# Expert tiles of two halves with an expert each, 36 in place of 39, and a second weight copy by VectorE

### Which function is being tuned?

```python
def _moe(x, router_w, w1, b1, w2, b2, gamma, beta):   # 4096 rows of 128, 8 experts, 2 of them per row
    logits = x_flat @ router_w
    gate_vals, gate_idx = jax.lax.top_k(logits, TOP_K)
    gate_w = jax.nn.softmax(gate_vals, axis=-1)
    gates = jnp.zeros_like(logits).at[jnp.arange(N)[:, None], gate_idx].set(gate_w)
    h = gelu(jnp.einsum('nd,edf->enf', x_flat, w1) + b1[:, None, :])        # hidden width 512
    out = jnp.einsum('enf,efd->end', h, w2) + b2[:, None, :]
    res = x_flat[None, :, :] + out
    ...                                                                     # mean and variance of each row
    normed = (res - mu) * jax.lax.rsqrt(var + LN_EPS)
    expert_out = normed * gamma[:, None, :] + beta[:, None, :]
    y = jnp.einsum('end,ne->nd', expert_out, gates)
```

### What was edited?

Halves with an expert each.

An expert's share is now rounded up to 128 slots. A tile still has 256 slots in two halves, but each half looks up its own expert, so 36 tiles always suffice. The first product, Gelu, the bias and the scaling are done by half: eight first products of 128 columns in place of four of 256, eight Gelu instructions in place of four, two bias additions in place of one. ScalarE still copies the first weights of the first half's expert into `w1s`; VectorE copies those of the second half's expert into `xnT`, a tile that is idle in this stage. The last batches of stores and of roots are cut anew.

```diff
-MTILES = (TILES * P * TOPK + E * (MW - 1)) // MW
+HALVES = (TILES * P * TOPK + E * (P - 1)) // P
+MTILES = (HALVES + MQ - 1) // MQ
 SLOTS = MTILES * MW
 SCOLS = SLOTS // P
 RING = 16
 TB = 8
 MIDDLE = TILES * P // 2
-BATCHES = [(j, 4) for j in range(0, MTILES - 3, 4)] + [(MTILES - 3, 2), (MTILES - 1, 1)]
+BATCHES = [(j, 4) for j in range(0, MTILES - 4, 4)] + [(MTILES - 4, 2), (MTILES - 2, 1), (MTILES - 1, 1)]
+ROOTS = [(j, 4) for j in range(0, MTILES - 4, 4)] + [(MTILES - 4, 2), (MTILES - 2, 2)]
+ROOT_OF = {j + i: b for b, (j, n) in enumerate(ROOTS) for i in range(n)}
...
             def shift(j):
 
-                e = pool.value_load(eid[0:1, j:j + 1], min_val=0, max_val=E - 1)
+                es = [pool.value_load(eid[0:1, MQ * j + q:MQ * j + q + 1], min_val=0, max_val=E - 1) for q in range(MQ)]
                 pool.wait_ge(s_xT_tr, j + 1)
-                rows = xt(j)
-                pool.tensor_tensor(rows, rows, eb2[:, bass.ds(e, 1), :].broadcast_to([P, MQ, D]), ALU.add).then_inc(s_xb_ready, 1)
+                for q in range(MQ):
+                    rows = xt(j)[:, q:q + 1, :]
+                    last = pool.tensor_tensor(rows, rows, eb2[:, bass.ds(es[q], 1), :], ALU.add)
+                last.then_inc(s_xb_ready, 1)
...
                 pe.wait_ge(s_w1s_ready, j + 1)
+                pe.wait_ge(s_w1x_ready, j + 1)
                 for h in range(2):
                     i = 2 * j + h
                     if i > 1:
                         pe.wait_ge(s_hid_ready, i - 1)
                     for c in range(2):
                         f = P * (2 * h + c)
-                        last = mm(bank[h][:, MW * c:MW * c + MW], w1s[:, j % 2, f:f + P], xT[:, j % 2, :], start=True, stop=True)
+                        for q, w in enumerate((w1s, xnT)):
+                            last = mm(bank[h][:, MW * c + P * q:MW * c + P * q + P], w[:, j % 2, f:f + P], xT[:, j % 2, P * q:P * q + P],
+                                      start=True, stop=True)
                     last.then_inc(s_hid_done, 1)
...
             def hidden(j):
 
-                e = act.value_load(eid[0:1, j:j + 1], min_val=0, max_val=E - 1)
+                es = [act.value_load(eid[0:1, MQ * j + q:MQ * j + q + 1], min_val=0, max_val=E - 1) for q in range(MQ)]
                 if j > 1:
                     act.wait_ge(s_o_done, j - 1)
                 for h in range(2):
                     i = 2 * j + h
                     act.wait_ge(s_hid_done, i + 1)
                     for c in range(2):
-                        last = nc.scalar.activation(hT[:, j % 2, 2 * h + c, :], bank[h][:, MW * c:MW * c + MW], ACT.Gelu,
-                                                    bias=b1_sb[:, bass.ds(e, 1), 2 * h + c])
+                        for q in range(MQ):
+                            last = nc.scalar.activation(hT[:, j % 2, 2 * h + c, P * q:P * q + P], bank[h][:, MW * c + P * q:MW * c + P * q + P],
+                                                        ACT.Gelu, bias=b1_sb[:, bass.ds(es[q], 1), 2 * h + c])
                     last.then_inc(s_hid_ready, 1)
...
-            chain.mark(v.tensor_scalar(counts[:, 0, :].bitcast(I32), upto[:, TILES - 1, :], float(MW - 1), None, ALU.add))
-            chain.wait()
-            chain.mark(v.tensor_scalar(counts[:, 1, :].bitcast(I32), counts[:, 0, :].bitcast(I32), -MW, None, ALU.bitwise_and))
+            chain.mark(v.tensor_scalar(counts[:, 0, :].bitcast(I32), upto[:, TILES - 1, :], float(P - 1), None, ALU.add))
+            chain.wait()
+            chain.mark(v.tensor_scalar(counts[:, 1, :].bitcast(I32), counts[:, 0, :].bitcast(I32), -P, None, ALU.bitwise_and))
...
+            def weights(j):
+
+                e = dve.value_load(eid[0:1, MQ * j + 1:MQ * j + 2], min_val=0, max_val=E - 1)
+                if j > 1:
+                    dve.wait_ge(s_hid_done, 2 * j - 2)
+                v.tensor_copy(xnT[:, j % 2, :], w1_sb[:, bass.ds(e, 1), :].rearrange("p a f -> p (a f)")).then_inc(s_w1x_ready, 1)
...
             dve.wait_ge(s_w_in, 16 * 12)
             dve.wait_ge(s_eid_ready, 1)
             dve.wait_ge(s_ebet_ready, 1)
+            weights(0)
+            weights(1)
             for j in range(MTILES):
+                if j + 2 < MTILES:
+                    weights(j + 2)
                 residual(j)
                 if not j:
                     responses()
@@ -1370,12 +1394,15 @@
                     if j % 4 == 0:
                         spreads(j - 4, 4)
                     elif j % 4 == 1:
+                        if j == MTILES - 3:
+                            spreads(MTILES - 4, 2)
                         scaled(j - 5)
                         scaled(j - 4)
                     elif j < MTILES - 1:
                         scaled(j - 4)
-            spreads(MTILES - 3, 3)
-            for j in range(MTILES - 5, MTILES):
+            scaled(MTILES - 5)
+            spreads(MTILES - 2, 2)
+            for j in range(MTILES - 4, MTILES):
                 scaled(j)
```

More of the change, by code:

```diff
@@ L148, in two_layer_kernel @@
         ends = sb("ends", [P, 2, E])
-        starts = sb("starts", [P, MTILES])
-        eidf = sb("eidf", [P, MTILES])
-        eid = ctx.enter_context(nc.sbuf_tensor("eid", [P, MTILES], I32))
+        starts = sb("starts", [P, MQ * MTILES])
+        eidf = sb("eidf", [P, MQ * MTILES])
+        eid = ctx.enter_context(nc.sbuf_tensor("eid", [P, MQ * MTILES], I32))
         pos = ctx.enter_context(nc.sbuf_tensor("pos", [P, TOPK, TILES], I32))
@@ L260, in two_layer_kernel @@
         s_w1s_ready = sem("w1s_ready")
+        s_w1x_ready = sem("w1x_ready")
         s_xb_ready = sem("xb_ready")
@@ L438, in _ @@
             pool.iota(token[:, :], pattern=[[P, TILES]], base=-MIDDLE, channel_multiplier=1, allow_small_or_imprecise_dtypes=True)
-            pool.iota(starts[:, :], pattern=[[MW, MTILES]], base=0, channel_multiplier=0, allow_small_or_imprecise_dtypes=True)
+            pool.iota(starts[:, :], pattern=[[P, MQ * MTILES]], base=0, channel_multiplier=0, allow_small_or_imprecise_dtypes=True)
             chain.mark(pool.iota(rank8[:, :], pattern=[[-1, E]], base=E, channel_multiplier=0,
@@ L461, in shift @@
             def shift(j):
-                e = pool.value_load(eid[0:1, j:j + 1], min_val=0, max_val=E - 1)
+                es = [pool.value_load(eid[0:1, MQ * j + q:MQ * j + q + 1], min_val=0, max_val=E - 1) for q in range(MQ)]
                 pool.wait_ge(s_xT_tr, j + 1)
-                rows = xt(j)
-                pool.tensor_tensor(rows, rows, eb2[:, bass.ds(e, 1), :].broadcast_to([P, MQ, D]), ALU.add).then_inc(s_xb_ready, 1)
+                for q in range(MQ):
+                    rows = xt(j)[:, q:q + 1, :]
+                    last = pool.tensor_tensor(rows, rows, eb2[:, bass.ds(es[q], 1), :], ALU.add)
+                last.then_inc(s_xb_ready, 1)
             def expert_roots(b, n):
                 pool.wait_ge(s_spread_ready, b + 1)
-                w = MQ * n
-                chain.mark(pool.tensor_scalar(vem[:, 0:w], mvm[:, 2 * GT * (b % 2):2 * GT * (b % 2) + w, 1], 1e-6, None, ALU.add))
+                if b:
+                    pool.wait_ge(s_root_ready, b)
+                w, at = MQ * n, MQ * (ROOTS[b][0] % 8)
+                chain.mark(pool.tensor_scalar(vem[:, 0:w], mvm[:, at:at + w, 1], 1e-6, None, ALU.add))
                 chain.wait()
-                pool.tensor_tensor(rsm[:, 2 * GT * (b % 2):2 * GT * (b % 2) + w], vem[:, 0:w], minus_half[:, 0:w], ALU.pow).then_inc(s_root_ready, 1)
+                pool.tensor_tensor(rsm[:, at:at + w], vem[:, 0:w], minus_half[:, 0:w], ALU.pow).then_inc(s_root_ready, 1)
             pool.wait_ge(s_w_in, 16 * 12)
@@ L489, in _ @@
                     expert_roots(j // 4 - 1, 4)
-            expert_roots(MTILES // 4, 3)
+            expert_roots(len(ROOTS) - 2, 2)
+            expert_roots(len(ROOTS) - 1, 2)
             pool.wait_ge(s_l1_in, 144)
@@ L711, in first @@
                         f = P * (2 * h + c)
-                        last = mm(bank[h][:, MW * c:MW * c + MW], w1s[:, j % 2, f:f + P], xT[:, j % 2, :], start=True, stop=True)
+                        for q, w in enumerate((w1s, xnT)):
+                            last = mm(bank[h][:, MW * c + P * q:MW * c + P * q + P], w[:, j % 2, f:f + P], xT[:, j % 2, P * q:P * q + P],
+                                      start=True, stop=True)
                     last.then_inc(s_hid_done, 1)
             def second(j):
-                e = pe.value_load(eid[0:1, j:j + 1], min_val=0, max_val=E - 1)
+                es = [pe.value_load(eid[0:1, MQ * j + q:MQ * j + q + 1], min_val=0, max_val=E - 1) for q in range(MQ)]
                 pe.wait_ge(s_hid_ready, 2 * j + 2)
@@ L723, in second @@
                         last = mm(bank[2 + j % 2][:, P * q:P * q + P], hT[:, j % 2, c, P * q:P * q + P],
-                                  w2_sb[:, bass.ds(e, 1), c, :].rearrange("p a d -> p (a d)"), start=(c == 0), stop=(c == FC - 1))
```

(21 more changed lines are left out.)

### What did one profiled run look like?

How to read it: one execution, slowest core, us unless ns; L and a number is a source line. 1 busy time by engine, 2 the same in 40 slices (tenths; PEclk the granted TensorE clock), 3 DMA queues, 4 the chain that set the end, 5 groups by cost and what they waited for, 6 DMA issues and landing times.

```text
span 523.9 us, 9098 instructions
## 1 busy us (share of the span) xinstructions
PE 451.5 (86%) x2698; PEld 323.3 (62%) x2698; DVE 363.7 (69%) x974; ACT 271.4 (52%) x646; POOL 308.3 (59%) x293
## 2 busy tenths in 40 slices
PE   0899977899999999999997058949997989899975
PEld 0898977788798898989995023315352534345333
DVE  4997888121654564565766775776998899897971
ACT  0324684557676677567645026724673747555300
POOL 6100004755576777677721779798989898766600
PEclk9999998799999999999999557969998999999995
DMA  8895000139486376372412110101010101000001
GB/s 188 215 307 153 2 1 21 46 104 312 155 225 180 106 205 197 107 192 67 68 41 72 50 51 0 46 16 31 29 37 26 41 20 41 21 1 20 10 10 42
DMA packets 57903, 45.26 MB, mean 86 GB/s; under 512 B 9632, under 2 KB 54176, under 8 KB 57856
## 3 DMA queue, kind: packets, MB, share of 16 engines
q1 hardware_dynamic: 53312, 35.37, 22.9%
q0 software_dynamic: 4544, 9.32, 8.2%
HBM read 35.17 MB, written 9.50 MB: 85 GB/s over the span
## 4 chain that ended last, share of the span: by engine, by line
PE 55%; POOL 22%; DVE 9%; issue 9%; ACT 2%; DMA 1%; SPq 1%; ACTq 0%; POOLq 0%; DVEq 0%
PE psum L712 13%; PE psum L723 13%; POOL w_sb L503 11%; POOL xg_all L531 5%; PE psum L806 5%; PE psum L575 3%; PE psum L576 3%; POOL rstd L514 2%; PE psum L810 2%; PE psum L677 2%; PE psum L699 2%; PE psum L597 2%; DMA x_all<-in_x 1%; POOL toep L531 1%; PE psum L663 1%
## 5 line engine op out<-in xcount | busy, mean ns | idle before, releaser
L457 POOL DMA_INDIRECT xt<-rows,source x62 | 60.6, 978 | 73.4 <-DVE source L1279 44.7
L503 POOL DMA_INDIRECT w_sb<-slots_out,pos x64 | 65.1, 1017 | 26.8 <-issue 26.8
L712 PE MATMUL psum<-xT,mid 128*128 128x256 f32 x312 | 76.0, 388 | 1.2 <-ACT mid L959 0.7
L723 PEld LDWEIGHTS psum<-w_sb,mid 128*128 128x128 f32 x624 | 75.7, 192 | 1.9
L723 PE MATMUL psum<-w_sb,mid 128*128 x624 | 75.8, 275 | 0.0
L959 ACT ACTIVATE mid<-psum,b_sb 128x256 f32<-128x256 f32 x156 | 61.4, 477 | 6.0 <-PE psum L712 2.3
L712 PEld LDWEIGHTS psum<-xT,mid 128*128 128x128 f32 x312 | 57.6, 195 | 8.4 <-issue 2.1
L1333 DVE TENSOR_TENSOR xt<-psum,xt 128x256 f32<-128x256 f32 x31 | 13.2, 424 | 68.2 <-PE psum L723 67.9
L575 PE MATMUL psum<-big 128*128 128x128 f32 (+5 forms) x224 | 47.0, 293 | 12.8 <-POOL big L414 11.8
L1405 DVE TENSOR_TENSOR toep<-psum,xn_all 128x1024 f32<-128x1024 f32 x32 | 38.8, 1219 | 21.0 <-PE psum L810 13.8
L576 PE MATMUL psum<-big 128*128 128x128 f32 (+2 forms) x224 | 45.2, 285 | 0.0
(11 more groups left out here) (213 smaller groups left out, 981.2 us busy)
## 6 DMA issues: line engine op xcount, KB each, us to landing
big<-impulse_responses SPq DMA_DIRECT2D x3, 2048.0 KB, 8.3
toep<-impulse_responses SPq DMA_DIRECT2D x3, 2048.0 KB, 11.8
w_sb<-in_w SPq DMA_DIRECT2D x8, 512.0 KB, 8.3
xn_all<-impulse_responses SPq DMA_DIRECT2D x2, 2048.0 KB
slots_out<-xt SPq DMA_DIRECT2D x7, 512.0 KB, 3.7
x_all<-in_x SPq DMA_DIRECT2D x4, 512.0 KB, 6.3
rows<-xn_all SPq DMA_DIRECT2D x4, 512.0 KB, 5.7
out_x<-mid SPq DMA_DIRECT2D x8, 256.0 KB, 2.3
```

The costliest lines, as they stand in the source:

```text
L457: pool.indirect_dma_start(out=xt(j)[:, q, :], out_offset=None, in_=xn_dram.ap(), in_offset=bass.IndirectOffsetOnAxis(ap=source[:, MQ * j + ...
L503: pool.indirect_dma_start(out=dst[:, t, :], out_offset=None, in_=slots_out.ap(), in_offset=bass.IndirectOffsetOnAxis(ap=pos[:, k, t:t + 1] ...
L712: last = mm(bank[h][:, MW * c:MW * c + MW], w1s[:, j % 2, f:f + P], xT[:, j % 2, :], start=True, stop=True)
L723: last = mm(bank[2 + j % 2][:, P * q:P * q + P], hT[:, j % 2, c, P * q:P * q + P], w2_sb[:, bass.ds(e, 1), c, :].rearrange("p a d -> p (a ...
```

### What were the times without the change?

| | |
|---|---|
| median of 3 | 525.45 us (524.99 to 529.76) |
| profiled execution, its own time | 525.76 us |
| its span | 523.9 us |
| busy over the span: TensorE (PE) | 451.5 us, 86% |
| VectorE (DVE) | 363.7 us, 69% |
| GpSimd (POOL) | 308.3 us, 59% |
| ScalarE (ACT) | 271.4 us, 52% |
| in the stretch 137 to 272 us, inside the expert tiles: PE / ACT / POOL / DVE busy | 134.54 / 89.89 / 88.60 / 75.97 us |
| granted TensorE clock in that stretch | 1.00 |

### What was expected?

TensorE was taken to bound the expert tiles: 9.5 us gained from three fewer tiles, less 1.5 for stalls and 0.5 for the first tile, plus 1.5 given back, so 525.5 - 9.0 = 516.5 us, range 511 to 523.

### What happened to the run time?

Slower: a run takes 0.84% more time than it did.

The changed kernel takes 531.66 us (median of 13, 528.26 to 533.97) against 525.89 us before (median of 13): a ratio of 1.0084, 95% interval 1.0057 to 1.0111. 516.5 us had been forecast. The expert tiles, from their first product to the convolution behind the last tile, took 176.6 us before (97.21 to 273.85) and take 182.5 us after (97.72 to 280.18), with three tiles fewer. By the forecast's arithmetic they should have taken about 167, so some 15 us were lost inside them.

A forecast was written before the change was run, and what follows sets the result against it.

The forecast's parts named there:

- the forecast's arithmetic: Expert tiles: 36 tiles at 3.79 us (136.4) against 39 at 3.74 (145.9), a gain of 9.5 us; convolutions and reversals stay.
- should fit beside TensorE: Expert tiles: added VectorE copies and ScalarE Gelus fit; ScalarE's tile 3.1 to 3.4 us, under TensorE's 3.79.
- 1.5 us for stalls: Expert tiles: charge for ScalarE having little time left where a convolution comes between tiles, 1.5 us.
- eight Gelus had been put at 2.1 to 2.3 us: ScalarE, per tile: eight Gelus of 128 columns take an estimated 2.1 to 2.3 us, against 1.57 for four of 256.
- the tight one: Tiles with a convolution between: ScalarE's 3.1 to 3.4 us a tile leaves little under 3.79 us there.
- the cost of a tile without stalls: TensorE, per tile: first product 1.78 us in place of 1.73, so a tile takes about 3.79 us.
- 9.5 us: Expert tiles: gain from 36 dearer tiles in place of 39, 136.4 against 145.9 us.
- The rival named ahead of time: ScalarE bounds expert tiles: eight Gelus about 3.2 us, tile about 4.4, time about 532; slower by over 1% had 0.10.
- the 0.62 allowed: VectorE's weight copy of 512 columns: no more than ScalarE's 0.62 us each, at most 22 us over 36 tiles.
- a first tile that waits for VectorE: Start of the expert tiles: a charge of 0.5 us for the first tile's wait.
- smaller routing tables and a shorter tail: Routing tables with fewer slot columns and a shorter tail of scaling: perhaps 1.5 us given back.

### Why was the prediction wrong?

**The main cause: TensorE's queue runs empty before the products, because its sequencer is released late by the eight Gelus and then does two register loads in a row.** Ahead of the second product of a tile the sequencer, which hands TensorE its instructions, reads the tile's expert numbers into registers, and does so while the engine works off the first product of the next tile. It can't begin before the last Gelu of the tile, because the second half of that first product waits for it: in 16 of 17 idle stretches the loads start 0.07 us after the last Gelu's end, in the other 0.13. From the start of the loads until it can go on that takes 0.76 us with one load and 1.41 us with two. In a tile behind a convolution it was ready 0.65 us ahead of the engine before the change, and 0.26 us behind it after. Counted from the convolution's end it was ready 1.44 us later than before: 0.65 for the second load, about 0.6 because the eight Gelus last longer and 0.2 because they start later, after a second register load on ScalarE's sequencer (0.95 us in that tile). TensorE was through with the first product only 0.53 us later. 17 of 36 second products found TensorE idle. With one load in place of two on TensorE the changed kernel took 523.67 us instead of 531.66, with four Gelus of 256 columns instead of eight of 128 it took 524.1, with both 520.73, which is 1% under the kernel before. (These three use one expert's bias or second matrix for both halves of a tile and so can't replace the changed kernel.) Either edit takes away most of what both do, so the two act together. Put alone into the kernel before (about 525.9), the second load cost 2.3 us and the eight Gelus, with ScalarE's second register load, 6.0.

**The step that failed: what is added "should fit beside TensorE", with 1.5 us for stalls.** That it fits was judged by busy time per tile, engine by engine. The busy times were right: eight Gelus had been put at 2.1 to 2.3 us and took 2.17, and ScalarE's tile of about 3 us stayed under TensorE's 3.79. But the loop is also a chain of hand-overs. Behind a convolution ScalarE first evicts it and copies the next channels, so Gelu starts only about 3 us after the convolution has ended, and the next first product waits for it half by half. The forecast named this place as the tight one, but what counted there was not the sum of ScalarE's work but the lead that TensorE's sequencer had, and it was 0.65 us. Nor was it the only place: five of the 17 idle stretches, with 2.1 of their 5.5 us, are of this kind. The doubled register loads were not in the sum at all: they are not counted as busy, and one load per tile left no trace in the chain of waits before. The stalls cost some 15 us of the expert tiles (182.5 us, where 167 without stalls had been expected), not 1.5: about 10 before second products (5.5 us idle, and about 0.26 us more for each of 17 restarts) and about 4 more than before in front of first ones (3.6 us idle against 0.7, with the restarts); about 1 us wasn't traced.

**Right: the cost of a tile without stalls.** Sixteen passes of 128 columns were put at 1.78 us for the first product and 3.79 us for the tile; the chain of waits shows 1.79 and 3.79. So three tiles fewer are worth 9.5 us only if TensorE's queue never runs empty. With one load and wide Gelus the expert tiles took 170.8 us, 5.8 less than before; 2.1 of the 3.7 us missing to 9.5 are one wait for VectorE's copy.

**The rival named ahead of time did not come about in its own terms.** It had a half's Gelu cost 0.4 us, ScalarE at 4.4 us a tile as the bound, and 532 us. The time is nearly that, the mechanism isn't: eight Gelus took 2.17 us, not 3.2, and ScalarE was no bound. No sum led to its 532 us, so that the time came out there is luck. The Trainium skill, "VectorE: DVE Perf Modes", section "The TRN2 errata — SBUF-src ops pay a fixed extra latency per instruction", gives ScalarE reading PSUM 172 cycles plus one per column at 1.2 GHz; by estimate that is 0.25 us for 128 columns and 0.36 for 256. The traces agree: from one Gelu's start to the next, worked out from the time of all and of the last, it is (2.17 - 0.39) / 7 = 0.25 us and (1.57 - 0.48) / 3 = 0.36. The instructions that the rival was priced by read SBUF.

**VectorE's copy was cheap, but not free.** It took 0.51 us on average (36 copies, 18.3 us), within the 0.62 allowed. Left out, with all else as changed, the kernel took 529.4 us, 2.3 less, most of it one stall of 2 us where the copy stands in order behind two tiles of scaling.

**Small terms.** 0.5 us had been charged for a first tile that waits for VectorE. It did start 0.5 us later (97.72 against 97.21), but by luck: ahead of it in the chain of waits stands ScalarE's copy (97.01 to 97.64), and with VectorE's copy left out it started at 97.66. 1.5 us had been credited to smaller routing tables and a shorter tail. From the last tile to the first gather the changed kernel took 12.4 us against 13.9, but 14.0 with the stalls gone, so this isn't that gain: near the end the chain of waits of the changed kernel runs through VectorE (from 273.88 on), and part of TensorE's last stalls doesn't reach the end.

What stays open: why the eight Gelus cost 6.0 us with the 39 tiles of before but 2.9 us with 36 tiles and one load on TensorE, how much of either is ScalarE's second register load, and what slows some of VectorE's scaling pairs from 0.6 to 1.8 us. In the instance shown GpSimd's additions run at the same time, which isn't proof.

### What carries over to other kernels?

Before adding work to an engine that has idle time, look at where it releases the bounding engine and how far ahead that engine's sequencer then is; here a lead of 0.65 us was used up by one more register load (0.65 us) and a release that came 0.8 us later. The loads stood behind the wait for the last Gelu; whether they would be free ahead of it wasn't tried. Count the sequencer's own instructions (register loads, register arithmetic) on the bounding engine as a cost between two batches of work, since no busy share shows them. Two small delays on one hand-over didn't add here (8.0 and 7.6 us gained apart, 10.9 together): test each alone and both together.

### What did the runs show of the hardware?

A register load of one number from SBUF took about 0.30 us on each of TensorE, VectorE, ScalarE and GpSimd (medians of 298, 303, 277 and 287 ns), with 0.15 to 0.19 us of register arithmetic behind it; two in a row on TensorE delayed it by 0.65 us more than one. The Trainium skill, "Advanced Engine Details and Errata", section "Sequencer and Instruction Queues", has the sequencer push engine instructions into a queue and execute control instructions itself. The trace agrees: in the undisturbed tiles the loads run while the engine still works, and the same 1.4 us then cost nothing.

In the changed kernel a product of sixteen passes took 1.79 us when it followed another without a gap and 2.05 us when TensorE had run idle, at a granted clock of 1.00 both times, so an idle stretch of 0.1 us cost three to four times that.
